# Sparse experts: contiguous slots per partition, and bias rows and first weights loaded during routing

### Which function is being tuned?

```python
probs = jax.nn.softmax(x_flat @ Wg, axis=-1)
vals, idx = jax.lax.top_k(probs, 2)
# each token goes to the next free slot of its two experts, at most C slots for each
dest = jnp.where(keep, a * C + pos, N * C)
buf = jnp.zeros((N * C, D), x.dtype).at[dest].set(x_flat[token], mode='drop').reshape(N, C, D)
h = jax.nn.relu(jnp.einsum('ncd,ndh->nch', buf, W1) + b1[:, None, :])
o = (jnp.einsum('nch,nhd->ncd', h, W2) + b2[:, None, :]).reshape(N * C, D)
gathered = o[jnp.minimum(dest, N * C - 1)]   # then weighted and summed for each token
```

### What does the change do?

Loads and stores of slots give each partition three adjacent slots instead of slots 88 apart. All experts' bias rows (`b2`, copied to 88 partitions), `b1`, and the weights of experts 0 to 3 are loaded in the routing stage, into buffers that are allocated ahead of it. The loop then loads three things for each expert, and for the first four only the slots.

```diff
+RAW = 4
+class ExpertBuffers:
+    def __init__(self, core, st):
+        self.w1 = [st.sb(f"es_w1{r}", [P, KD, HID]) for r in range(RAW)]
+        self.w2 = [st.sb(f"es_w2{r}", [P, KD, D]) for r in range(RAW)]
+        self.b1 = st.sb("es_b1", [P, E2, KD])
+        self.b2 = st.sb("es_b2", [TOK, E2, D])
+        self.loaded = [core.sem(f"es_loaded{r}") for r in range(RAW)]
+        self.b1_in, self.b2_in = core.sem("es_b1_in"), core.sem("es_b2_in")
...
@@ route_two, block.sync
             sp.dma_start(w[:, :, :], A["L1_ffn_Wg"].rearrange("(k p) e -> p k e", p=P)).then_inc(loaded, 16)
+            for r in range(RAW):
+                sp.dma_start(early.w1[r][:, :, :], A["L1_ffn_W1"][r, :, :].rearrange("(k p) h -> p k h", p=P)).then_inc(early.loaded[r], 16)
+                sp.dma_start(early.w2[r][:, :, :], A["L1_ffn_W2"][r, :, :].rearrange("(k p) h -> p k h", p=P)).then_inc(early.loaded[r], 16)
+            sp.dma_start(early.b1[:, :, :], A["L1_ffn_b1T"]).then_inc(early.b1_in, 16)
+            sp.dma_start(early.b2[:, :, :], A["L1_ffn_b2"].unsqueeze(0).broadcast_to([TOK, E2, D])).then_inc(early.b2_in, 16)
...
@@ experts_sparse
-        LOADS = 4
+        LOADS = 3
...
+        def first_round(n):
+            return isinstance(n, int) and n < RAW
...
                 sp.wait_ge(biased, n + 1)
                 one = bass.ds(n, 1)
-                sp.dma_start(x[r][:, :, :], buf[bass.ds(n * STRIDE, STRIDE), :].rearrange("(q p) c -> p q c", p=TOK)).then_inc(loaded[r], 16)
-                sp.dma_start(w1[r][:, :, :], A["L1_ffn_W1"][one, :, :].rearrange("n (k p) h -> p (n k) h", p=P)).then_inc(loaded[r], 16)
-                sp.dma_start(w2[r][:, :, :], A["L1_ffn_W2"][one, :, :].rearrange("n (k p) h -> p (n k) h", p=P)).then_inc(loaded[r], 16)
-                sp.dma_start(b2[r][:, :], A["L1_ffn_b2"][one, :].broadcast_to([TOK, D])).then_inc(loaded[r], 16)
-
-            sp.dma_start(b1[:, :, :], A["L1_ffn_b1T"]).then_inc(b1_in, 16)
+                sp.dma_start(x[r][:, :, :], buf[bass.ds(n * STRIDE, STRIDE), :].rearrange("(p q) c -> p q c", p=TOK)).then_inc(loaded[r], 16)
+                if not first_round(n):
+                    sp.dma_start(w1[r][:, :, :], A["L1_ffn_W1"][one, :, :].rearrange("n (k p) h -> p (n k) h", p=P)).then_inc(loaded[r], 16)
+                    sp.dma_start(w2[r][:, :, :], A["L1_ffn_W2"][one, :, :].rearrange("n (k p) h -> p (n k) h", p=P)).then_inc(loaded[r], 16)
...
-                    done = dve.tensor_tensor(o[s][:, q, :], op[q][0:TOK, 0:D], b2[r][:, :], ALU.add)
+                    done = dve.tensor_tensor(o[s][:, q, :], op[q][0:TOK, 0:D], b2[:, bass.ds(n, 1), :].rearrange("p a c -> p (a c)"), ALU.add)
...
+            dve.wait_ge(b2_in, 16)
             dve.wait_ge(hi_x, 1)
...
-                pool.dma_start(obuf[bass.ds(n * STRIDE, STRIDE), :].rearrange("(q p) c -> p q c", p=TOK), o[r % 2][:, :, :]).then_inc(stored[r % 2], 16)
+                pool.dma_start(obuf[bass.ds(n * STRIDE, STRIDE), :].rearrange("(p q) c -> p q c", p=TOK), o[r % 2][:, :, :]).then_inc(stored[r % 2], 16)
```

More of the change, by code:

```diff
@@ L1774, with route_two @@
 NOWHERE = 1e6
-def route_two(core, A, XT, XM, buf, slot_to, slot_from, weight, bypass):
+RAW = 4
[7 more added lines that the diff above has]
+        self.b1_in, self.b2_in = core.sem("es_b1_in"), core.sem("es_b2_in")
+def route_two(core, A, XT, XM, buf, slot_to, slot_from, weight, bypass, early):
     loaded = core.sem("rt_loaded")
@@ L1928, in _, with experts_sparse @@
             assert count == LAST, (count, LAST)
-def experts_sparse(core, A, buf, obuf):
-    RAW = 4
-    loaded = [core.sem(f"es_loaded{r}") for r in range(RAW)]
+def experts_sparse(core, A, buf, obuf, early):
+    loaded, b1_in, b2_in, b1, b2 = early.loaded, early.b1_in, early.b2_in, early.b1, early.b2
     x_turned = core.sem("es_x_turned")
@@ L1953, in experts_sparse @@
         x = slots(RAW, "x", [TOK, NT, D])
-        w1, w2 = slots(RAW, "w1", [P, KD, HID]), slots(RAW, "w2", [P, KD, D])
-        b2 = slots(RAW, "b2", [TOK, D])
-        b1 = st.sb("es_b1", [P, E2, KD])
+        w1, w2 = early.w1, early.w2
         xhi, xlo = slots(2, "xhi", [P, KD, STRIDE], F32R), slots(2, "xlo", [P, KD, STRIDE], F32R)
@@ L1962, in experts_sparse @@
         o = slots(2, "o", [TOK, NT, D])
-        b1_in = core.sem("es_b1_in")
         turn = st.ps("es_turn", [P, KD, 512])
@@ L2283, in program @@
             weight, bypass = st.sb("weight", [P, K2, T]), st.sb("bypass", [P, T])
+            ahead = ExpertBuffers(core, st)
             with Stage(core) as early:
@@ L2286, in program @@
                 normalise(core, "ln_mx", core.X, XT, natural=XM)
-                route_two(core, A, XT, XM, buf, slot_to, slot_from, weight, bypass)
-            experts_sparse(core, A, buf, obuf)
+                route_two(core, A, XT, XM, buf, slot_to, slot_from, weight, bypass, ahead)
+            experts_sparse(core, A, buf, obuf, ahead)
             combine_two(core, XM, obuf, slot_from, weight, bypass, out)
```

### What does the profiler show before the change?

How to read it: one execution, slowest core, us unless ns; L and a number is a source line. 1 busy time by engine, 2 the same in 40 slices (tenths; PEclk the granted TensorE clock), 3 DMA queues, 4 the chain that set the end, 5 groups by cost and what they waited for, 6 DMA issues and landing times. The chain is left out here.

```text
span 4397.1 us, 68659 instructions
## 1 busy us (share of the span) xinstructions
PE 3738.3 (85%) x20052; PEld 2778.3 (63%) x20052; DVE 2588.3 (59%) x4544; ACT 1672.8 (38%) x2699; POOL 1124.5 (26%) x1018
## 2 busy tenths in 40 slices
PE   4999657689999999999999999995699985993381
PEld 3888532256666666666666666663699984992371
DVE  4787536477767676776767677434433345444264
ACT  2777333114343434343434443442433332320250
POOL 0000000013343333343434333440233321002315
PEclk8999879669999999999999999996899997995695
DMA  2323027610010101001010100000311122533474
GB/s 103 109 109 123 33 84 258 156 37 6 6 41 5 41 6 41 6 4 42 4 43 4 40 6 6 3 0 2 105 52 57 52 72 84 182 144 100 138 216 115
DMA packets 166159, 289.43 MB, mean 66 GB/s; under 512 B 47155, under 2 KB 143781, under 8 KB 156914
## 3 DMA queue, kind: packets, MB, share of 16 engines
q1 hardware_dynamic: 155148, 256.98, 18.7%
q0 software_dynamic: 10864, 30.67, 2.2%
HBM read 214.88 MB, written 72.97 MB: 65 GB/s over the span
## 5 line engine op out<-in xcount | busy, mean ns | idle before, releaser
L1152 ACT ACTIVATE at_P<-at_S 128x512 f32<-128x512 f32 x1352 | 808.7, 598 | 922.4 <-PE at_S L1199 792.9
L1039 DVE TENSOR_REDUCE at_part<-at_T 128x512 f32 (+1 forms) x1092 | 745.6, 690 | 407.3 <-PE at_T L1176 405.4
L1024 POOL TENSOR_TENSOR at_even<-at_even,at_P 128x512 f32<-128x512 f32 x568 | 732.3, 1289 | 810.8 <-ACT at_P L1152 804.7
L1214 PE MATMUL at_UR<-at_P,at_V 128*64 128x512 f32 x2496 | 598.9, 596 | 0.0
L1199 PE MATMUL at_S<-at_Qhi,at_Khi 98*128 (+1 forms) x1248 | 523.8, 420 | 1.5 <-ACT at_P L1152 1.4
L1199 PE MATMUL at_S<-at_Qlo,at_Khi 98*128 (+1 forms) x1248 | 488.8, 392 | 0.0
L1199 PE MATMUL at_S<-at_Qhi,at_Klo 98*128 (+1 forms) x1248 | 488.0, 391 | 0.0
L1176 PE MATMUL at_T<-at_Khi,at_Qhi 98*128 (+1 forms) x1092 | 425.3, 400 | 0.0
L1052 DVE TENSOR_TENSOR at_odd<-at_odd,at_P 128x512 f32<-128x512 f32 x560 | 404.7, 723 | 27.6 <-ACT at_P L1152 7.4
L1021 POOL TENSOR_TENSOR at_even<-at_P 128x512 f32<-128x512 f32 x56 | 72.1, 1287 | 1363.1 <-ACT at_P L1152 994.9
L1214 PEld LDWEIGHTS at_UR<-at_P,at_V 128*64 128x64 f32 x2496 | 182.6, 137 | 357.4 <-issue 331.8
(11 more groups left out here) (311 smaller groups left out, 6902.3 us busy)
## 6 DMA issues: line engine op xcount, KB each, us to landing
ga_adj<-in_adj_dram SPq DMA_DIRECT2D x26, 1664.0 KB, 6.8
ca_adj<-in_adjT_dram SPq DMA_DIRECT2D x26, 1664.0 KB
ed_rows<-combine SPq DMA_DIRECT2D x52, 512.0 KB, 3.7
es_w<-in_L_ffn_W_dram SPq DMA_DIRECT2D x64, 256.0 KB
qc<-lu_hilo SPq DMA_DIRECT2D x32, 416.0 KB, 3.1
kc<-lu_hilo SPq DMA_DIRECT2D x32, 416.0 KB, 3.2
slots_in<-rt_zero POOLq DMA_DIRECT2D x11, 768.0 KB, 14.0
es_x<-slots_in SPq DMA_DIRECT2D x32, 264.0 KB
```

The costliest lines, as they stand in the source:

```text
L1024: pool.tensor_tensor(even[:, :], even[:, :], Pr[slot_p(kind, j)][:, :], ALU.add).then_inc(even_sum, 1)
L1039: dve.tensor_reduce(part[:, at, n:n + 1].rearrange("p a t -> p (a t)"), Tp[slot][:, :], AX.X, ALU.max).then_inc(top_part, 1)
L1152: act.activation(Pr[slot_p(kind, j)][:, :], Sp[slot_s(kind, j)][:, :], ACT.Exp, scale=SCALE).then_inc(expd, 1)
L1214: done = pe.matmul(Up[half * UP:(half + 1) * UP, :], V[b][:, j, :], Pr[slot_p(kind, j)][:, :], start=(j < 2), stop=(j >= T - 2))
```

### How fast was the old version?

| | |
|---|---|
| median of three runs | 4403.65 us (4401.21 to 4404.77) |
| profiled execution | 4398.72 us, span 4397.1 us |
| zeroing of the slot buffer, first and last issue | 3986.2 and 3993.5 us |
| scatter's 52 indirect DMAs, first and last issue | 4043.0 and 4109.0 us |
| experts, first to last transposes | 4123.8 to 4293.9 us |
| TensorE busy, 4180 to 4280 us | 81.03 of 100 us, granted clock 1.00 |
| loads of one expert | slots 264 KB, weights 2 x 256 KB, bias rows 88 KB |
| store of one expert | 264 KB |

### Did it help?

Change in run time: -0.39%.

| | before | after |
|---|---|---|
| median | 4403.65 us (4401.21 to 4408.57, 5 runs) | 4388.03 us (4381.72 to 4389.62, 5 runs) |
| profiled execution | 4398.72 us, span 4397.1 us | 4389.62 us, span 4388.0 us |

The ratio is 0.9961, with a 95% interval from 0.9946 to 0.9975: the change saves 15.6 us of the medians, and 11 to 24 us by the interval.

A forecast was written before the change was run, and what follows sets the result against it. The prediction took PE's 29.4 us of waits on loads as the loop's bound. Its terms, 14 + 4 + 3 = 21 us off 4403.65 us, gave 4382 us, between 4371 and 4393 in 8 of 10 cases.

The forecast's parts named there:

- What sets the pace: Sparse experts' loop: a bias add releases the load four experts on; from add to transposes 6.7 us, bandwidth alone not limiting.
- PE's wait of 29.4 us: Experts' loop: PE's 26 waits on loads after the first load, 29.4 us in all, taken as the bound on the gain.
- How much shorter the round gets: Experts' loop: 0.8 to 1.2 us off 6.7 us, so 0.4 to 0.6 us a step, about 14 us over some 27 steps.
- The first experts' waits: Experts' loop: the first experts' weights are no longer queued, which takes 3 us out of the loop's waits.
- The start: Start of the experts: b1's issue goes and expert 0 loads only slots; PE starts at 4120 instead of 4123.8, 4 us.
- The early loads' cost: Routing stage: about 5 MB of loads issued behind the gate's weights should be hidden, as the scatter waits until 4043.
- The way to a slower kernel: Routing stage: early 5 MB delays gate's weights or zeroing by 25 us, round keeps its length, about 4415 us; slower 0.02.

The follow-up runs named there:

- second trace of before: The kernel before, with no edit, timed against itself: 4406.2 us against 4405.28 us, ratio 1.0006 (0.9995 to 1.0016).

### Why was the prediction right, and where a step missed?

The forecast was 4382 us (4371 to 4393), faster; measured were 4388.03 us, 15.6 us less than before where 21.7 us were forecast. The direction and the main mechanism held; the size of the loop's gain was too large, and one smaller term had no wait behind it. (A step is the time from one expert's transposes to the next one's; a round is the time from the end of an expert's bias add, which releases a load, to the transposes that need the load.)

**What sets the pace: right.** The prediction said that the loop is a round of latency (bias add, load of the expert four on, transposes of that expert), not the transfers. In one place it has the transposes three steps after the add and in its sum two. Two is right: in the changed kernel the add that ends at 4228.00 us releases the load for the second transposes from there, at 4233.79 us. The round is the main cause of the outcome, and it is shown: with nothing changed but the load released more than a step earlier, PE's waits for loads in the loop went from 24.1 us to none, the step from 5.07 to 4.04 us, and the kernel was 33 us faster than the changed one, at 4354.81 us. The same bytes then moved at 260 instead of 209 GB/s. The change itself gains mostly because it shortens this round: the median went from 6.63 us (6.78 us in a second trace of before) to 5.94 us. The prediction also held that PE's wait of 29.4 us bounds what the loop can give. That is too low: with the earlier release the time from the first transposes to the last bias add fell from 181.1 us in the kernel before to 139.9 us, by 41.2 us.

**How much shorter the round gets: too large.** The prediction took 0.8 to 1.2 us off the round and so 0.4 to 0.6 us off each of 27 steps, 14 us. By the medians the round lost 0.7 us (0.8 us against the second trace). One round covers two steps, and the step of experts 8 to 31 went from 5.38 to 5.07 us: 0.3 us each, 7.0 us over 23 steps. Against the second trace of before (5.63 us) it is 0.56 us each, 13 us. So the estimate of 14 us was at the upper end of what two traces of the same kernel give. Both parts of the change had a share: the slots' layout alone gave a round of 6.32 us, the early loads alone 6.21 us, both 5.94 us. The prediction counted two thirds of the packets gone from loads and stores alike; that is so for the loads (1 KB packets became 3 KB), but the stores' packets only went from 4 to 6 KB, a third of them.

**The first experts' waits: wrong.** The prediction took 3 us off the loop's waits because the first experts' weights would no longer stand in the queue. There was no such wait: in the kernel before, PE waits for no load between the transposes of expert 0 and those of expert 4. Its first waits after the start are those for experts 4 and 6:

```profile
4146.32 1.14 PE L2008 MATMUL es_turn<-ident,es_x 88*128 88x88 f32 x6 [2.56 <-DMA es_b<-in_L_ffn_b_dram]
...
4158.43 0.68 PE L2008 MATMUL es_turn<-ident,es_x 88*128 88x88 f32 x6 [2.35 <-DMA es_b<-in_L_ffn_b_dram]
```

The time from the first transposes to those of expert 8 was 46.0 us in both traces of before and 46.4 us after (43.5 us with the early loads and slots 88 apart; there the mean granted clock from expert 4 to expert 8 was 0.93, against 0.86 in the changed kernel). The loads of experts 4 to 7 are released by the same bias adds as ever, and until then nothing is loaded, as the changed kernel's stretch after its first loads shows:

```profile
4126.00:4137.00 11.00, 9.56 (x61) 9.29 (x61) 5.03 (x9) 5.65 (x12) 0.00 (x0) 0.66 0.00 0
```

Its DMA share is 0.00 for 11 us, while PE works. The first load of the loop is issued at 4137.59. PE then waits 1.90 us for expert 4 and 3.29 us for expert 6, together as much as before (5.2 and 4.9 us), and its clock falls after each. With these weights loaded in the experts' stage again the kernel took 4387.36 us, so loading them early was worth nothing measurable.

**The start: right.** Forecast were 4 us; from the scatter's last DMA to the first transposes it is 11.3 instead of 14.8 us, so 3.5 us (4.2 us against the second trace of before, which has 15.5 us). Of this the early weights make 1.7 us (13.0 us without them). The layout alone left the start at 15.5 us, so the rest comes in the main with the early bias rows and `b1`.

**The early loads' cost: right, none.** The 5 MB issued behind the gate's weights left PE's wait for those weights at 2.9 us, the issue of the zeroing's 11 DMAs at 9.26 us, and routing with the scatter at 123.4 us (124.9 us before). The way to a slower kernel that the prediction named, the early loads delaying the gate's weights or the zeroing, needed 25 us there. Its 4415 us do not follow from its terms: 25 us more with the loop's 14 us not gained, but 4 and 3 us still saved, is 4422 us. The bias add that reads its row by a register takes 1.08 us for three, against 1.07 us before.

**Left out of the sum:** a last store that ends sooner. From the last bias add to combining it is 6.3 us in every trace with three adjacent slots and 7.0 us in every other.

Together: 3.5 us at the start, 7.0 us in the loop (13 us against the other trace of before) and 0.7 us at the last store make 11 to 17 us, and 15.6 us were timed. So the forecast came within 6 us with one term of 3 us that had nothing behind it and one of 0.7 us missing.

### What carries over to other kernels?

When an engine waits for loads while the DMA engines are partly idle, follow one set of buffers around: what releases its load, how long until the data is there, and how many steps that spans. Making the transfer smaller shortens only one part of such a round; here that, with a shorter start, gave 15.6 us, while releasing the set when its last reader is done, instead of when the whole step is done, gave 33 us more. The change made that possible without using it: while the four loads of a set shared one release, it was the bias row that had to stay until the end. Loading the first items early moves only the first wait, if the next ones are still released by the old round.

### What did the runs show of the hardware?

A wait of PE can cost more than its length, when the clock falls after it. In the changed kernel PE waits 1.90 us at 4143.63 and 3.29 us at 4156.75, and these stretches follow (granted clock third from the end; 0.50 is the lower of the two levels, 1.2 GHz):

```profile
4142.00:4144.00 2.00, 0.37 (x3) 0.37 (x4) 0.00 (x0) 0.39 (x1) 0.30 (x1) 0.94 0.77 201
4144.00:4146.00 2.00, 2.00 (x13) 2.00 (x12) 1.73 (x3) 2.00 (x5) 0.00 (x0) 0.50 0.94 339
4146.00:4148.00 2.00, 2.00 (x14) 2.00 (x14) 0.84 (x2) 0.01 (x1) 0.00 (x0) 0.71 0.17 57
4148.00:4150.00 2.00, 2.00 (x21) 2.00 (x20) 1.89 (x5) 1.59 (x4) 0.53 (x1) 1.00 0.00 0
...
4157.50:4159.50 2.00, 2.00 (x12) 2.00 (x11) 2.00 (x4) 1.63 (x4) 0.00 (x0) 0.50 0.47 164
```

PE does 13 matmuls in 2 us at 0.50 and 21 at 1.00. From expert 4 to expert 8 it took 24.9 us so, of which 5.2 us are waits (3.29 us for expert 6 and 1.95 us for expert 8); with the earlier release and no waits it took 16.2 us. So 3.5 us came on top of the waits (24.9 - 16.2 - 5.2). I estimate that some 2.3 us of them are the clock's, as at a clock of 1.00 the steps of experts 8 to 31 cost 0.3 us each on top of their waits (3.5 - 4 x 0.3). The length of one wait does not decide: for expert 26 PE waits 2.81 us, longer than the 1.90 us for expert 4, and the clock stays at 1.00 after it.

```profile
4261.17 0.67 PE L2025 MATMUL es_turn<-ident,es_x 88*128 88x88 f32 x6 [2.81 <-DMA es_w<-in_L_ffn_W_dram]
```

```profile
4261.18:4265.39 4.21, 4.21 (x37) 4.13 (x38) 3.56 (x7) 3.64 (x7) 0.00 (x0) 1.00 0.50 179
```

The Trainium skill, "TensorE: Matmul & The Clock Gate", section "HAM oscillation — how this bites in real kernels", describes a loop whose waits on DMAs bring the clock down, so that the next work starts slow; the stretches after 4143.63 and 4156.75 agree. The same thing is much of why the kernel before varies. In its longer trace, steps of 5.6 us without a wait followed waits of 1.8 to 3.1 us several times. From expert 8 to expert 31 that trace took 6.0 us more than the other, at a mean clock of 0.95 instead of 1.00, and only 2.0 us of them are longer waits.

With three adjacent slots for each partition the issue of a store on GpSimd takes 0.52 us instead of 0.78 us, and of the four loads an expert needed the fourth cost SP 0.33 us and a gap of 0.2 us ahead of it, at the very end of the load. With the earlier release the DMA engines carried 260 GB/s at a share of 0.88 with weights in packets of 1 KB, so the changed kernel's loop, at 209 GB/s, was below what they can carry.
